# Two PSUM tiles, four load places, earlier row copies, later centres and one maximum in a centre-smoothing convolution

### What is the reference?

```python
sim = jnp.einsum('bchw,nc->bnhw', _l2_normalize(features, axis=1), _l2_normalize(centroids, axis=1))
idx = jnp.argmax(sim, axis=1)
mask = jax.nn.one_hot(idx, N, axis=1, dtype=features.dtype)
sum_x = jnp.einsum('bnhw,bchw->bnc', mask, features)
count = jnp.sum(mask, axis=(2, 3))[:, :, None]
cent = sum_x / jnp.maximum(count, 1.0)
delta = jnp.einsum('bnhw,bnc->bchw', mask, cent) - features
alpha = jnp.exp(-jnp.mean(jnp.square(delta), axis=1, keepdims=True))
x = features + alpha * delta
out = jnp.einsum('bchw,oc->bohw', x, fc_w[:, :, 0, 0]) + fc_b[None, :, None, None]
return jax.nn.relu(out)
```

### What does the change do?

- Where a step has no block of an older image to convolve (the first image), odd blocks are transposed into the PSUM tile of the blended blocks (`yt_ps`), even ones into `xt_ps`, and TensorE adds the block before to the sums after those transposes in place of ahead of them.
- In the first image loads go to four places in place of two; the two further ones are blend slots that are not yet in use.
- GpSimd copies the rows of the next block ahead of the gathers of the present one, in one copy of four in place of two of two.
- At a change of image VectorE computes the centres at the end of its step, behind maximum, index, mask and blend.
- `top` holds one maximum for each pixel, made by one reduction over all four tiles, and is broadcast to the eight values that the index search takes.

```diff
-        top = sb("top", [P, T, 8])
+        top = sb("top", [P, T])
...
+        def alone(b, j, u):
+            return live(b, j, u, 0) and not live(b, j, u, CONV)
+        def first_image(b):
+            return isinstance(b, int) and b == 0
+        def stage_of(b, u):
+            if first_image(b) and u >= 2:
+                return blend[:, u].rearrange("p t c -> p (t c)").rearrange("p (k n) -> p k n", k=KC)
+            return stage[:, u % 2]
+        def xt_of(b, j, u):
+            if alone(b, j, u) and u % 2:
+                return yt_ps[:, :, :].rearrange("p k n -> p (k n)").rearrange("p (t c) -> p t c", t=T)
+            return xt_ps[:, :, :]
+        def before(b, j, u):
+            if u:
+                return b, j, u - 1
+            if isinstance(j, int) and j == 0:
+                return (b - 1 if isinstance(b, int) else b), GROUPS - 1, U - 1
+            return b, (j - 1 if isinstance(j, int) else j), U - 1
...
+        def rows_place(b, j, u):
+            return ring_group(b, j, 1) * U + u + 1 if u + 1 < U else ring_group(b, j, 2) * U
...
                 i = nth(b, j, u)
                 if live(b, j, u, 0):
-                    if behind(b, j, u, 2):
-                        sp.wait_ge(s_xt, done(i - 2))
-                    sp.dma_start(stage[:, u % 2], x_v[b, :, :, bass.ds((j * U + u) * PIX, PIX)]).then_inc(s_load[u % 2], 16)
+                    lag = U if first_image(b) else 2
+                    if behind(b, j, u, lag):
+                        sp.wait_ge(s_xt, done(i - lag))
+                    elif u >= 2:
+                        sp.wait_ge(s_const, 5)
+                        sp.wait_ge(s_setup_pe, KC)
+                    sp.dma_start(stage_of(b, u), x_v[b, :, :, bass.ds((j * U + u) * PIX, PIX)]).then_inc(s_load[u], 16)
...
-                if not live(b, j, u, GATHER):
-                    return
-                n = nth(b, j, u) - GATHER
-                fresh = isinstance(j, int) and j == 0 and u == 0
-                if behind(b, j, u, GATHER + U):
-                    pool.wait_ge(s_gather[u], landed(T * (b * GROUPS + j - GROUPS) - 1))
-                    pool.wait_ge(s_yt, done(n - U, KC))
-                if fresh and behind(b, j, u, GATHER + 1):
-                    pool.wait_ge(s_gather[U - 1], landed(T * GROUPS * (b - 1) - 1))
-                pool.wait_ge(s_index, done(n))
-                kept = index[:, bass.ds(ring_group(b, j, 1) * U + u, 1)].rearrange("p a t -> p (a t)")
-                nc.gpsimd.tensor_copy(rows[:, u, 0:T // 2], kept[:, 0:T // 2]).then_inc(s_rows[0], 1)
-                if fresh:
+                i = nth(b, j, u)
+                n = i - GATHER
+                gathers = live(b, j, u, GATHER)
+                fresh = isinstance(j, int) and j == 0 and u == 0 and gathers
+                ahead = (u + 1) % U
+                if gathers:
+                    if behind(b, j, u, GATHER + 1):
+                        pool.wait_ge(s_rows, done(n, 2))
+                    if behind(b, j, u, GATHER + U):
+                        pool.wait_ge(s_yt, done(n - U, KC))
+                    elif u >= 2:
+                        pool.wait_ge(s_xt, done(BLOCKS - U + u))
+                    if fresh:
+                        if behind(b, j, u, GATHER + 1):
+                            pool.wait_ge(s_gather[U - 1], landed(T * GROUPS * (b - 1) - 1))
+                        pool.wait_ge(s_centre, b)
+                if gathers and not behind(b, j, u, GATHER + 1):
+                    pool.wait_ge(s_index, 1)
+                    nc.gpsimd.tensor_copy(rows[:, 0, :], index[:, 0, :]).then_inc(s_rows, 2)
+                    pool.wait_ge(s_rows, 2)
+                if gathers:
+                    if behind(b, j, u, ROWS + U):
+                        pool.wait_ge(s_gather[ahead], landed(T * ((b * GROUPS + j) - GROUPS + (u + 1) // U) - 1))
+                    else:
+                        pool.wait_ge(s_index, done(i - ROWS))
+                    kept = index[:, bass.ds(rows_place(b, j, u), 1)].rearrange("p a t -> p (a t)")
+                    if fresh:
+                        nc.gpsimd.tensor_copy(rows[:, ahead, 0:T // 2], kept[:, 0:T // 2]).then_inc(s_rows, 1)
+                        pool.wait_ge(s_const, 5)
+                        pool.dma_start(table, centre[:, :]).then_inc(s_table, 16)
+                        pool.wait_ge(s_table, landed(b - 1))
+                        nc.gpsimd.tensor_copy(rows[:, ahead, T // 2:T], kept[:, T // 2:T]).then_inc(s_rows, 1)
+                    else:
+                        nc.gpsimd.tensor_copy(rows[:, ahead, :], kept).then_inc(s_rows, 2)
+                if gathers:
                     pool.wait_ge(s_const, 5)
-                    pool.wait_ge(s_centre, b)
-                    pool.dma_start(table, centre[:, :]).then_inc(s_table, 16)
-                    pool.wait_ge(s_table, landed(b - 1))
-                nc.gpsimd.tensor_copy(rows[:, u, T // 2:T], kept[:, T // 2:T]).then_inc(s_rows[1], 1)
-                pool.wait_ge(s_const, 5)
-                pool.wait_ge(s_rows[0], done(n))
-                pool.wait_ge(s_rows[1], done(n))
-                for t in range(T):
-                    pool.indirect_dma_start(blend[:, u, t, :], None, table,
-                                            bass.IndirectOffsetOnAxis(rows[:, u, t:t + 1], 0)
-                                            ).then_inc(s_gather[u], 16)
+                    for t in range(T):
+                        pool.indirect_dma_start(blend[:, u, t, :], None, table,
+                                                bass.IndirectOffsetOnAxis(rows[:, u, t:t + 1], 0)
+                                                ).then_inc(s_gather[u], 16)
...
                     if behind(b, j, u, RING):
                         act.wait_ge(s_y, done(i - RING))
                     nc.scalar.activation(image[:, bass.ds(ring_group(b, j) * U + u, 1)].rearrange("p a t c -> p (a t) c"),
-                                         xt_ps[:, :, :], ACT.Copy).then_inc(s_kept, 1)
+                                         xt_of(b, j, u), ACT.Copy).then_inc(s_kept, 1)
                     if behind(b, j, u, 1):
                         act.wait_ge(s_sum, done(i - 1))
-                    nc.scalar.activation(x_hi[:, :, 0:C], xt_ps[:, :, :], ACT.Copy).then_inc(s_hi, 1)
+                    nc.scalar.activation(x_hi[:, :, 0:C], xt_of(b, j, u), ACT.Copy).then_inc(s_hi, 1)
                     act.wait_ge(s_found, done(i))
...
                     dve.wait_ge(s_index, done(i - 1))
                     if behind(b, j, u, 2):
                         dve.wait_ge(s_sum, done(i - 2))
-                    nc.vector.tensor_tensor(x_lo[:, :, :], xt_ps[:, :, :], x_hi[:, :, 0:C].bitcast(FP32),
+                    nc.vector.tensor_tensor(x_lo[:, :, :], xt_of(*before(b, j, u)), x_hi[:, :, 0:C].bitcast(FP32),
                                             ALU.subtract).then_inc(s_lo, 1)
...
-                if isinstance(j, int) and j == 0 and u == 0 and live(b, j, u, 1):
-                    dve.wait_ge(s_sum, done(i - 1))
-                    nc.vector.tensor_scalar(count[:, 0:1], sum_ps[:, C:C + 1], 1.0, None, ALU.max).then_inc(s_cchain, 1)
-                    dve.wait_ge(s_cchain, b * 2 - 1)
-                    nc.vector.reciprocal(count[:, 1:2], count[:, 0:1]).then_inc(s_cchain, 1)
-                    dve.wait_ge(s_cchain, b * 2)
-                    if behind(b, j, u, BLOCKS + 1):
-                        dve.wait_ge(s_table, landed(b - 2))
-                    nc.vector.tensor_scalar(centre[:, :], sum_ps[:, 0:C], count[:, 1:2], None, ALU.mult).then_inc(s_centre, 1)
                 if live(b, j, u, 0):
-                    dve.wait_ge(s_const, 5)
                     dve.wait_ge(s_sim, done(i))
-                    for t in range(T):
-                        last = nc.vector.max(top[:, t, :], sim_ps[:, t, :])
-                    last.then_inc(s_top, 1)
+                    nc.vector.reduce_max(top[:, :], sim_ps[:, :, :], AX_X).then_inc(s_top, 1)
                     dve.wait_ge(s_const, 5)
                     dve.wait_ge(s_top, done(i))
                     for t in range(T):
-                        last = nc.vector.max_index(found[:, t, :], top[:, t, :], sim_ps[:, t, :])
+                        last = nc.vector.max_index(found[:, t, :], top[:, t:t + 1].to_broadcast([P, 8]), sim_ps[:, t, :])
                     last.then_inc(s_found, 1)
                     dve.wait_ge(s_found, done(i))
...
+                if isinstance(j, int) and j == 0 and u == 0 and live(b, j, u, 1):
+                    ...
+                        dve.wait_ge(s_table, landed(b - 2))
+                    nc.vector.tensor_scalar(centre[:, :], sum_ps[:, 0:C], count[:, 1:2], None, ALU.mult).then_inc(s_centre, 1)
...
+            def sums(b, j, u):
+                i = nth(b, j, u)
+                if live(b, j, u, 1):
+                    first = isinstance(j, int) and j == 0 and u == 1
```

(45 more changed lines are left out.)

### Where does the old version spend its time?

How to read it: one execution, slowest core, us unless ns; L and a number is a source line. 1 busy time by engine, 2 the same in 40 slices (tenths; PEclk the granted TensorE clock), 3 DMA queues, 4 the chain that set the end, 5 groups by cost and what they waited for, 6 DMA issues and landing times.

```text
span 3982.4 us, 97719 instructions
## 1 busy us (share of the span) xinstructions
PE 3827.0 (96%) x26630; PEld 3453.3 (87%) x26630; DVE 3675.0 (92%) x10810; ACT 3134.7 (79%) x8201; POOL 2560.0 (64%) x3097
## 2 busy tenths in 40 slices
PE   6789999999999999999999999999999999999976
PEld 6789899898988989898998989899898989989744
DVE  4479999999999999999999999999999999999865
ACT  3258888888888888888888888888888888888765
POOL 0046677776767666676766667576676757667676
PEclk8789999999999999999999999999999999999999
DMA  2246666666666666666666666666666766666544
GB/s 83 74 152 218 207 217 218 211 218 212 217 211 221 219 209 220 208 217 213 220 217 212 217 211 221 207 218 218 211 220 208 222 206 221 217 211 221 184 157 146
DMA packets 378264, 807.44 MB, mean 203 GB/s; under 512 B 49712, under 2 KB 50304, under 8 KB 378240
## 3 DMA queue, kind: packets, MB, share of 16 engines
q1 hardware_dynamic: 279168, 537.28, 43.2%
q0 software_dynamic: 99072, 269.88, 20.7%
HBM read 537.22 MB, written 269.75 MB: 203 GB/s over the span
## 4 chain that ended last, share of the span: by engine, by line
PE 83%; DVE 5%; issue 4%; POOL 3%; DMA 2%; ACT 2%; DVEq 0%; SPq 0%; POOLq 0%; ACTq 0%
PE conv_ps L468 20%; PE sim_ps L443 20%; PE xt_ps L456 11%; PE conv_ps L473 10%; PE yt_ps L434 10%; PE sum_bank L418 6%; PE sum_bank L420 6%; POOL blend L240 2%; DMA stage<-in_x_dram 2%; DVE x_lo L344 1%; ACT x_hi L295 1%; DVE blend L392 1%; DVE found L380 1%; DVE top L375 1%; DVE blend L351 0%
## 5 line engine op out<-in xcount | busy, mean ns | idle before, releaser
L240 POOL DMA_INDIRECT blend<-centre_table,rows x2048 | 2190.2, 1069 | 894.1 <-issue 467.7
L443 PE MATMUL sim_ps<-class_t,stage 128*128 128x80 f32 x8192 | 992.4, 275 | 6.2 <-DMA stage<-in_x_dram 2.8
L443 PEld LDWEIGHTS sim_ps<-class_t,stage 128*128 128x128 f32 x8192 | 967.7, 194 | 13.0 <-issue 11.8
L291 ACT ACTIVATE image<-xt_ps 128x1024 f32 (+1 forms) x512 | 525.6, 1027 | 499.1 <-PE xt_ps L456 497.8
L392 DVE SCALAR_TENSOR_TENSOR blend<-blend,alpha,image 128x256 f32<-128x256 f32 x2048 | 855.7, 478 | 27.5 <-ACT alpha L286 27.5
L281 ACT ACTIVATE square<-blend 128x256 bf16<-128x256 f32 x2048 | 829.9, 416 | 50.5 <-DVE blend L351 48.4
L468 PE MATMUL conv_ps<-y_hi,w_hi 128*128 128x512 f32 x2048 | 861.2, 420 | 8.6 <-ACT y_hi L276 8.6
L268 ACT ACTIVATE result<-conv_ps,bias 128x512 f32<-128x512 f32 x1024 | 648.0, 684 | 229.7 <-PE conv_ps L473 229.7
L468 PE MATMUL conv_ps<-y_hi,w_lo 128*128 128x512 f32 x2048 | 816.8, 399 | 0.0
L344 DVE TENSOR_TENSOR x_lo<-xt_ps,x_hi 128x1024 fp32r<-128x1024 f32 x512 | 623.3, 1217 | 103.4 <-ACT index L299 100.9
L351 DVE TENSOR_TENSOR blend<-blend,image 128x1024 f32<-128x1024 f32 x512 | 621.9, 1215 | 61.5 <-DMA blend<-centre_table,rows 60.9
(11 more groups left out here) (47 smaller groups left out, 3666.6 us busy)
## 6 DMA issues: line engine op xcount, KB each, us to landing
stage<-in_x_dram SPq DMA_DIRECT2D x512, 512.0 KB
out_dram<-result SPq DMA_DIRECT2D x512, 512.0 KB
blend<-centre_table,rows POOLq DMA_INDIRECT x2048
centre_table<-centre POOLq DMA_DIRECT2D x16, 80.0 KB, 2.0
blend<-in_L_conv_fc_w_dram SPq DMA_DIRECT2D x1, 256.0 KB, 2.7
blend<-in_L_conv_centroids_dram SPq DMA_DIRECT2D x1, 80.0 KB, 1.9
bias<-in_L_conv_fc_b_dram SPq DMA_DIRECT2D x1, 1.0 KB, 2.6
```

Source lines behind the costliest of these rows:

```text
L240: pool.indirect_dma_start(blend[:, u, t, :], None, table, bass.IndirectOffsetOnAxis(rows[:, u, t:t + 1], 0)).then_inc(s_gather[u], 16)
L443: last = nc.tensor.matmul(sim_ps[:, t, :], stage[:, u % 2, k, t * P:(t + 1) * P], class_t[:, k, :], start=(k == 0), stop=(k == KC - 1))
```

### What were the times without the change?

| what | us |
|---|---|
| median time of three executions | 3987.13 |
| the profiled execution's own time | 3984.23 |
| its span | 3982.4 |
| PE busy | 3827.0 (96%) |
| DVE busy | 3675.0 (92%) |
| ACT busy | 3134.7 (79%) |
| POOL busy | 2560.0 (64%) |
| DVE L375, the eight largest, x2048 | 347.8 |
| DVE L380, find index, x2048 | 454.0 |

### Did it help?

Run time stayed within half a per cent, down by 0.31%.

The changed kernel takes 3974.03 us (median of 20 executions, 3970.01 to 3982.78) against 3987.28 us before (20 executions): ratio 0.9969, 95% interval 0.9963 to 0.9975, faster by 0.3%. The forecast was 3897 us, between 3862 and 3938. The profiled execution took 3979.35 us, with a span of 3977.5 us.

What follows compares the result with a forecast made beforehand. The prediction took TensorE as the bound in the middle of the run, leaving first image, last image and image changes to move: 3987 - 75 - 22 + 7 = 3897 us, range 3862 to 3938.

Steps and rivals of the forecast that it cites:

- the two ends: First and last image: both at 6.81 us a block before, forecast to save about 75 us and about 22 us.
- The step that failed: Image changes: centres some 3 us later delay table and first gathers, priced at 0.5 us on each of 15, 7 us.
- the inner blocks: Middle of the run: TensorE busy 189.61 of 190 us at full clock, so no time was to move there.
- the ring: First image: dependent operations repeated each block, 6.81 us before, estimated 4.0 to 4.6 us after; 4.4 us saves about 75 us.
- the right wait: Last image: GpSimd's 0.78 us between row copy and first gather goes, with one copy; 0.7 us a block, about 22 us.
- next limit: Last image: squares, alpha, blend and transposes would limit a block near 6.0 us, against 6.81 us before.
- The forecast of the slow side: First image's clock stays low, nothing won there, each later centre costs 4 us: about 4025 us; chance of slower 0.04.

### Why was the prediction wrong: the late centres met a store and a load?

**The main cause.** Putting the centres at the end of VectorE's step cost 118 us over 15 image changes, 7.9 us each, and ate nearly all of the 123 us that the two ends gained. With the centres alone put back in front, the changed kernel took 3846.36 us, 128 us less and 3.5% under the kernel before; with nothing but the late centres, the kernel before took 4095.79 us, 110 us more. The same move costs about the same with and without the rest of the change, so the other parts do not cause it.

**The step that failed.** The prediction saw that table and gathers would come some 3 us later and that a blend was already waiting 1.08 us at a change (that was one change; such waits came to 3 us over all 16), and put 0.5 us on each of 15 changes, 7 us in all. It measured 118 us, 17 times as much; the misses on the two ends, 11 and 14 us, are small beside that and went the other way. It took the 3 us as if all else kept its length, and most of it as slack. Two things were left out:

- *What the later transfer meets.* In the kernel before, the 80 KB table was written between two pairs of store and load, and landed in 2.0 us. In the changed kernel it is issued at 381.74 us, beside a store at 381.80 and a load at 382.44, 512 KB each, and takes 3.7 us (median of 16); the last gather of the first block then ends 4.6 us behind its issue. Together with the later start the blend waits 6.9 us at this change, the one at 380 us. The slow landing of the table is not the whole of it: with nothing but the late centres in the kernel before, the table landed in 2.6 us, and the last gather at the change at 473 us still ended 3.9 us behind its issue, beside the next pair. Moving the centres only 1.7 us earlier puts the table a microsecond ahead of the pair, and gives back 121 us; leaving them late and holding the pair until the table has landed gives back 93 us, and leaves 34 of the 128 us. So most of the cost is not the 3 us but the transfers that they run into. The Trainium skill, "DMA: Bandwidth & Descriptors", section "Issuing engines are not separate DMA queues", says that transfers started by different engines run on the same 16 DMA engines and interleave; the landings of 2.0 us ahead of the pair and 3.7 us beside it agree.
- *What the stall does to the clock.* TensorE stood idle for 3.33 and 2.32 us, with little work between, and its granted clock then showed 0.50, its lower level of 1.2 GHz, from 401 to 411 us, and 0.69 and 0.94 in the 5 us on either side. With matmuls that nobody reads in those two gaps the clock stayed at 1.00 from 360 to 440 us and 40 us came back, though the blend waits still came to 107 us, against 109. The Trainium skill, "TensorE: Matmul & The Clock Gate", section "What's actually happening", says that the throttled state is the default and activity releases it; the run with the gaps filled agrees.

**What was right.** TensorE bounds the inner blocks, and neither the single maximum nor the new row copies moved them: 7.25 us a block before and after. The maximum did get shorter: one reduction of 0.48 us in place of four instructions of 0.68 us together.

**First image: the ring was cut as said, the gain a little larger.** The prediction cut the ring of sums, transposes, image copy, x_hi and x_lo to sums, x_hi and x_lo, at 4.4 us a block, 75 us saved. Measured: 3.95 us a block, and the first centre 86 us earlier. TensorE is 97% busy there (106.79 of 110 us) at a clock of 1.00 where it was 0.80, so the clock came back in full. The prediction had TensorE at some 85% and the ring as the limit still; the sums took 1.1 us (94.17 to 95.31 us), near the short end of their 1.0 to 1.7 us, and TensorE itself now sets the pace.

**Last image: the right wait, the wrong next limit, too small.** The prediction took 0.7 us off a block of 6.81 us, as it held that the chain of squares, alpha, blend and transposes would set the pace at about 6.0 us, and came to 22 us. Measured: 5.51 us a block, and 36 us less behind the last centre. GpSimd went on to the next gather 0.16 us after its row copy, where it had waited 0.78 us, with one copy in place of two. The gathers, whose length the prediction left as it was, got shorter too: 120 of them took 119.72 us in place of 131.55 us, some 0.4 us a block. The chain that was thought to be the next limit ran faster than 6.0 us. GpSimd stayed the limit: its work of 132.80 us, its 27.8 us of short gaps between gathers and 4.6 us behind row copies fill the 165 us.

**The forecast of the slow side** had named later centres at 4 us a change as the danger. The change did go that way and further, at 7.9 us, while the first image kept its gain. That the kernel still came out 0.3% faster is luck in part: both ends gained more than was forecast, 25 us together.

What stays open: how the 118 us split exactly between the later start, the landings and the clock. Centres first give back 128 us, the pair held 93 us and the gaps filled 40 us, and these overlap: with the pair held the clock stayed at 1.00 from 1790 to 1870 us round a change, where it was 0.91 round the same change of the changed kernel.

### What carries over to other kernels?

When a change delays the issue of a small transfer on which a chain hangs, lay its new time over the large transfers of the same step: here crossing into such a pair cost more than the delay itself, and a shift of 1.7 us undid most of it. Price a stall of TensorE with the slower matmuls behind it as well, and read the granted clock after the gap, not only the idle time. When a large change moves the time little, mark each stage by an event that both traces have (here the centres), and compare the stages before looking for one cause.

### What did the runs show of the hardware?

An 80 KB write from GpSimd's queue landed in 2.0 us where 1 MB from SyncE's queue began a microsecond or more behind it, in 3.7 us where that began 0.06 us behind it, and in 2.6 us where it began 0.2 us behind it in the kernel before with late centres. A gather's last rows came 4.6 us behind their issue where such a pair had gone out 2 us ahead of that (389.06 us), and 2.7 us where the pair went out beside its end. This is not a rule: at the change at 465 us of the kernel before they came 4.2 us behind (475.36 to 479.58 us), with the nearest pair some 5 us ahead, for a reason that no run shows. After two idle gaps of 3.3 and 2.3 us TensorE ran at its lower clock for some 10 us, and 16 matmuls of the similarity took 3.54 us in place of 1.91:

```profile
388.82 1.91 PE L503 MATMUL sim_ps<-class_t,stage 128*128 128x80 f32 x16
...
403.73 3.54 PE L503 MATMUL sim_ps<-class_t,stage 128*128 128x80 f32 x16
```

This timeline is of the changed kernel, one block ahead of the stall and the next behind it.
